# Row maxima by blocks of 32 queries, and other makers and orders for the first projections

## The edit

The four masked and the other score matmuls of a unit, for the row maxima, take 32 queries of all four heads at once (a block) instead of 128 queries of one head. For this the stacked queries lie in the order block, head, query. In the masked chunk, block b needs only the key tiles up to b, so that its matmul and its reduction have 128(b + 1) columns; the two smallest blocks share a bank. The mask is now zero but for its last 128 columns, and a block reads its last columns. `w_low`, the low parts of w_kv and w_q, moves from VectorE to GpSimd. The first two projections do their passes with the high weights first (`early`), before the fourth tile is transposed, and the passes with the low weights after. The second norm goes over in three parts instead of two, the first gate matmuls wait for the high part of the normed rows alone and take the low part last, and the banks of the first gate and up products are chosen by which are free. The slots in AT are new almost throughout.

```diff
@@ -54,67 +55,69 @@
...
 GAP = 16
-AFTER_A = 26
+EARLY_ITEMS = 2
+AFTER_A = 29
...
-    "xn": (0, 0, 6, 6, 13, 17, 22, 26),
-    "xt": (0, 0, 0, 0, 1, 2, 6, 9),
...
-    "projection": (0, 0, 0, 0, 0, 2, 6, 9, 11, 15),
...
-    "rotated": (17, 17, 32, 32, 33, 44, 49, 49, 53, 53),
...
-    "w_q_hi": (9, 9, 10, 10),
-    "w_kv_lo": (0, 0, 0, 0),
-    "w_q_lo": (4, 5, 6, 10),
...
-    "c_xt": (70, 70),
...
+    "xn": (0, 3, 3, 4, 7, 9, 12, 22),
+    "xt": (0, 0, 0, 4, 5, 6, 7, 11),
...
+    "early": (0, 0),
+    "projection": (0, 4, 4, 4, 4, 6, 9, 12, 16, 18),
...
+    "rotated": (12, 21, 22, 25, 26, 39, 39, 48, 49, 51),
...
+    "w_q_hi": (4, 4, 4, 4),
+    "w_kv_lo": (2, 3, 4, 6),
+    "w_q_lo": (8, 12, 14, 14),
...
+    "c_xt": (69, 69, 70),
...
...
@@ -347,8 +350,20 @@
 
-        pieces = [(u, h, c) for u in range(UNITS) for h in range(REP) for c in range(unit(u)[0] + 1)]
+        pieces = []
+        for u in range(UNITS):
+            first = unit(u)[0] * BLOCKS
+            if first > 0:
+                pieces += [(u, False, ((b, 0, BANK, 0),)) for b in range(BLOCKS)]
+            pieces += [(u, True, ((3, first, 4 * P, 0),)), (u, True, ((2, first, 3 * P, 0),)),
+                       (u, True, ((1, first, 2 * P, 0), (0, first, P, 2 * P)))]
         C_PARTS = ((0, 0, KV_HEADS), (1, 0, 2), (1, 2, 3), (1, 3, 4))
+
+        C_NORM = ((0, 0, KV_HEADS), (1, 0, 2), (1, 2, 4))
+
+        def norm_parts(t):
+
+            return [n for n, part in enumerate(C_NORM) if part[0] == t]
 
...
@@ -360,9 +375,24 @@
 
+        def by_block(ap):
+
+            return ap.rearrange("p (b h q) -> p b h q", b=BLOCKS, q=STEP)
+
+        def by_head(ap):
+
+            return ap.rearrange("p (h b q) -> p b h q", b=BLOCKS, q=STEP)
+
+        def first_piece(u):
+            return min(n for n, (v, _, _) in enumerate(pieces) if v == u)
+
         def maxima_of(u):
 
-            return neg_part[u % 4][:].rearrange("p (h c) -> p h c", h=REP)
+            return neg_part[u % 4][:].rearrange("p (b c) -> p b c", b=BLOCKS)
+
+        def mask_by_max(n):
+
+            return pieces[n][1] and pieces[n][0] in MAX_MASKS
 
...
@@ -394,6 +424,21 @@
 
+        def xt_part(buf, n):
+
+            t, first, stop = C_NORM[n]
+            return buf[:].rearrange("p (c t) -> p c t", c=DC)[:, first:stop, t * P:(t + 1) * P]
+
+        def xt_scores(n):
+
+            _, first, stop = C_NORM[n]
+            return bank(item_bank("c_xt", n)).rearrange("p (c t) -> p c t", c=DC)[:, first:stop, :]
+
+        def strided(ap, n):
+
+            _, first, stop = C_NORM[n]
+            return ap.rearrange("p (k c) -> p k c", c=DC)[:, :, first:stop]
+
         def wo_chunk(buf, c):
...
@@ -506,6 +560,10 @@
                                        ALU.mult).then_inc(a_shift, 1)
+                for c in at("w_kv_lo", j):
+                    w_low(False, c)
+                for c in at("w_q_lo", j):
+                    w_low(True, c)
                 for n in at("k_lo", j):
...
@@ -538,15 +596,14 @@
                 n = last_piece(u)
-                c = pieces[n][2]
                 maximum = maxima_of(u)[:, :, 0]
-                if c > 0:
+                if unit(u)[0] > 0:
                     maximum = neg_max[u % 4][:]
                     pool.wait_ge(b_max, u - KV_HEADS + 1)
                 else:
                     pool.wait_ge(b_part_max, n + 1)
                 wait(pool, b_mt_ps, u - 3)
-                both = max_parts[u % 4][:].rearrange("p (h s) -> p h s", h=REP)
+                both = max_parts[u % 4][:].rearrange("p (b s) -> p b s", b=BLOCKS)
                 pool.tensor_copy(both[:, :, 0], maximum).then_inc(b_max_hi, 1)
...
@@ -607,7 +664,7 @@
                     act.wait_ge(b_qt_ps, u + 1)
-                    act.activation(q_stack[2 * u], bank(qt_bank(2 * u)), ACT.Copy).then_inc(b_qt_sb[0], 1)
+                    act.activation(by_block(q_stack[2 * u]), by_head(bank(qt_bank(2 * u))), ACT.Copy).then_inc(b_qt_sb[0], 1)
                 for n in at("xt_hi", j):
...
@@ -760,29 +810,26 @@
                                       ALU.subtract).then_inc(a_xt_lo, 1)
-                for c in at("w_kv_lo", j):
-                    w_low(False, c)
-                for c in at("w_q_lo", j):
-                    w_low(True, c)
                 for u in at("q_stacked_odd", j):
                     dve.wait_ge(b_qt_ps, u + 1)
-                    dve.tensor_copy(q_stack[2 * u + 1], bank(qt_bank(2 * u + 1))).then_inc(b_qt_sb[1], 1)
+                    dve.tensor_copy(by_block(q_stack[2 * u + 1]), by_head(bank(qt_bank(2 * u + 1)))).then_inc(b_qt_sb[1], 1)
 
             def row_maximum(n):
                 if n == 0:
                     dve.wait_ge(mask_dma, 32)
-
-                u, h, c = pieces[n]
-                if h == 0 and c == 0:
+                u, diagonal, segments = pieces[n]
+                if n == first_piece(u):
                     wait(dve, b_max_parts, u - 3)
                 dve.wait_ge(b_by_query, n + 1)
-                scores = bank(item_bank("piece", n))
-                if c == unit(u)[0]:
-                    dve.tensor_tensor_reduce(scores, scores, mask_q[:], -1.0, -MASKED, ALU.add, ALU.min,
-                                             maxima_of(u)[:, h:h + 1, c]).then_inc(b_part_max, 1)
-                else:
-                    dve.tensor_reduce(maxima_of(u)[:, h:h + 1, c], scores.unsqueeze(1), axis=AX_X,
-                                      op=ALU.max, negate=True).then_inc(b_part_max, 1)
+                for b, _, cols, at in segments:
+                    scores = bank(item_bank("piece", n), cols, at)
+                    maximum = maxima_of(u)[:, b:b + 1, 1 if diagonal and unit(u)[0] > 0 else 0]
+                    if diagonal:
+                        last = dve.tensor_tensor_reduce(scores, scores, mask_q[:, BANK - cols:], -1.0, -MASKED, ALU.add,
+                                                        ALU.min, maximum)
+                    else:
+                        last = dve.tensor_reduce(maximum, scores.unsqueeze(1), axis=AX_X, op=ALU.max, negate=True)
+                last.then_inc(b_part_max, 1)
 
...
@@ -885,15 +932,14 @@
                     moments(x, t, c_stats, c_mean)
-                for t in at("c_xn", s):
+                for n in at("c_xn", s):
+                    t = C_NORM[n][0]
                     dve.wait_ge(c_rstd, t + 1)
-                    dve.tensor_scalar(xn[t][:], bank(item_bank("c_proj", t)), mean_var[:, 2 * t:2 * t + 1], rstd[:, t:t + 1],
+                    dve.tensor_scalar(strided(xn[t][:], n), strided(bank(item_bank("c_proj", t)), n), mean_var[:, 2 * t:2 * t + 1], rstd[:, t:t + 1],
                                       ALU.subtract, ALU.mult).then_inc(c_xn, 1)
-                for t in at("c_xt_lo", s):
-                    dve.wait_ge(c_xt_hi, t + 1)
-                    dst, hi = (b[:].rearrange("p (c t) -> p c t", c=DC)[:, :, t * P:(t + 1) * P]
-                               for b in (xt_lo, xt_hi))
-                    dve.tensor_tensor(dst, bank(item_bank("c_xt", t)).rearrange("p (c t) -> p c t", c=DC), f32(hi),
+                for n in at("c_xt_lo", s):
+                    dve.wait_ge(c_xt_hi, n + 1)
+                    dve.tensor_tensor(xt_part(xt_lo, n), xt_scores(n), f32(xt_part(xt_hi, n)),
                                       ALU.subtract).then_inc(c_xt_lo, 1)
...
@@ -947,10 +993,14 @@
 
-            def split_product(dst, lhs, rhs, lhs_low_done=None, chunks=range(DC)):
+            def split_product(dst, lhs, rhs, lhs_low_done=None, chunks=range(DC), rhs_low_done=None):
 
                 passes = [(0, b, c) for c in chunks for b in range(2)] + [(1, 0, c) for c in chunks]
+                if rhs_low_done:
+                    passes = [(a, 0, c) for a in range(2) for c in chunks] + [(0, 1, c) for c in chunks]
                 for k, (a, b, c) in enumerate(passes):
+                    if rhs_low_done and k == 2 * len(chunks):
+                        pe.wait_ge(*rhs_low_done)
                     if lhs_low_done and k == 2 * len(chunks):
...
@@ -974,9 +1024,25 @@
                         keep_warm(WARM_TILES[n], warm[:, 0:P], warm)
+                for i in at("early", j):
+                    n = items_a[i][1]
+                    for a in range(2):
+                        pe.wait_ge((a_xt_hi, a_xt_lo)[a], n + 1)
+                        for c in range(DC):
+                            if a == 0:
+                                pe.wait_ge(w_hi_done[False], c + 1)
+                            pe.matmul(bank(proj_bank(i), 2 * KV), lhs_chunk((lhs_hi, lhs_lo)[a], n, c),
+                                      w_chunk(w_hi, False, c), start=a == 0 and c == 0, stop=False)
                 for i in at("projection", j):
                     own, n = items_a[i]
                     cols = D if own else 2 * KV
+                    if i < EARLY_ITEMS:
+                        for c in range(DC):
+                            pe.wait_ge(w_lo_done[own], c + 1)
```

(121 more changed lines are left out.)

69 lines of the change are left out of this document (10 added, 59 removed), and 6 rows, old and new, of the table AT.

## The computation

```python
h = layernorm(x)                       # x: 2 x 1024 x 512, f32
q, k, v = h @ wq, h @ wk, h @ wv       # 16 query heads, 4 key/value heads, 32 wide
q, k = rope(q), rope(k)
s = q @ k.T / sqrt(32); s[key > query] = -inf
x = x + (softmax(s) @ v) @ wo          # four query heads share one key/value head
h = layernorm(x)
g, u = h @ Wg.T, h @ Wu.T              # 4096 wide, Wg, Wu, Wd from 4-bit codes and block scales
x = x + (gelu(g) * u) @ Wd.T
```

## Where the time went without the edit

| what | us |
|---|---|
| time, median of 3 | 263.06 (262.97 to 263.21) |
| profiled execution, its own time | 262.86 |
| its span, slowest core (core 6) | 261.0 |
| spans, cores 0 to 3 | 243.1 to 243.5, mean granted clock 0.998 to 1.000 |
| spans, cores 4 to 7 | 260.4 to 261.0, mean granted clock 0.882 to 0.885 |
| TensorE busy on core 6 | 253.3 (97%) |
| GpSimd, VectorE, ScalarE busy on core 6 | 172.2, 194.0, 166.7 |

### Profiler output for the unedited kernel

The page is one execution under the profiler, slowest core; times in us unless marked ns, Lnnn a source line. Parts: engine busy times, 40 slices in busy tenths (PEclk is TensorE's granted clock), DMA queues, the critical chain, the costliest instruction groups (busy, mean ns, idle before and its releaser), DMA issues.

```text
span 261.0 us, 4627 instructions; the slowest of 8 cores (243.1 to 261.0 us)
## 1 busy us (share of the span) xinstructions
PE 253.3 (97%) x1634; PEld 212.5 (81%) x1634; DVE 194.0 (74%) x349; ACT 166.7 (64%) x252; POOL 172.2 (66%) x162
## 2 busy tenths in 40 slices
PE   8789999999999999999999999999999999999994
PEld 2479989677656666759999999999999999999983
DVE  3588787796677893577999769669888898863432
ACT  3676937666664477346886676677778877665320
POOL 7438634512127043543999989889999999999540
PEclk9998888888888888888888888889999999999999
DMA  7996930013000005005433551461365330000002
GB/s 171 308 306 180 279 123 3 0 43 120 0 3 0 1 3 162 0 3 161 139 86 108 152 150 47 128 163 48 114 163 152 85 116 12 4 0 3 0 0 80
DMA packets 7350, 23.59 MB, mean 90 GB/s; under 512 B 928, under 2 KB 1056, under 8 KB 7072
## 3 DMA queue, kind: packets, MB, share of 16 engines
q1 hardware_dynamic: 7328, 23.30, 30.8%
HBM read 22.77 MB, written 0.52 MB: 89 GB/s over the span
## 4 chain that ended last, share of the span: by engine, by line
PE 85%; DVE 4%; issue 3%; DMA 3%; POOL 2%; ACT 1%; POOLq 1%; SPq 0%; DVEq 0%
PE psum L956 42%; PE psum L1147 16%; PE psum L1058 8%; PE psum L1013 5%; PE psum L1033 5%; DMA x_keys<-in_x_keys 3%; PE psum L944 2%; PE psum L1002 2%; PE psum L1038 1%; PE psum L966 1%; POOL dn_lo L535 1%; PE psum L1084 1%; PE psum L1075 1%; PE psum L973 1%; POOLq L123 1%
## 5 line engine op out<-in xcount | busy, mean ns | idle before, releaser
L535 POOL TENSOR_TENSOR gu_lo<-w,gu_hi 128x1024 fp32r<-128x1024 f32 x32 | 76.8, 2419 | 20.1 <-ACT gu_hi L650 19.9
L956 PE MATMUL psum<-q_stacks,gu_hi 128*128 128x256 f32 x512 | 73.5, 289 | 0.0
L956 PEld LDWEIGHTS psum<-q_stacks,gu_hi 128*128 128x128 f32 x512 | 69.0, 202 | 1.7 <-DVE q_stacks L896 0.5
L650 ACT ACTIVATE gu_hi<-w 128x1024 fp32r<-128x1024 f32 x32 | 33.8, 1058 | 13.9 <-PE psum L956 7.7
L956 PE MATMUL psum<-q_stacks,gu_lo 128*128 128x256 f32 x256 | 42.0, 289 | 0.0
L535 POOL TENSOR_TENSOR dn_lo<-w,dn_hi 128x1024 fp32r<-128x1024 f32 x16 | 38.6, 2414 | 1.2 <-ACT dn_hi L650 1.2
L956 PEld LDWEIGHTS psum<-q_stacks,gu_lo 128*128 128x128 f32 x256 | 36.4, 202 | 0.0
L853 DVE TENSOR_TENSOR w<-values,psum 128x1024 f32<-128x1024 fp8e5 x28 | 33.9, 1212 | 0.5 <-ACT psum L644 0.5
L665 ACT ACTIVATE probs<-psum 128x512 f32<-128x512 f32 (+1 forms) x40 | 21.0, 549 | 14.2 <-PE psum L1033 5.8
L922 DVE SCALAR_TENSOR_TENSOR y_buf<-y_buf,psum 128x512 f32<-128x512 f32 x16 | 11.0, 687 | 24.7 <-ACT y_buf L711 24.7
L1147 PE MATMUL psum<-dn_hi,act_hi 128*128 128x512 f32 x64 | 26.1, 408 | 0.2 <-POOL act_lo L581 0.2
(11 more groups left out here) (116 smaller groups left out, 460.9 us busy)
## 6 DMA issues: line engine op xcount, KB each, us to landing
codes<-in_codes SPq DMA_DIRECT2D x16, 768.0 KB, 6.1
gu_s<-in_gu_scales SPq DMA_DIRECT2D x16, 256.0 KB, 3.1
x_keys<-in_x_keys SPq DMA_DIRECT2D x8, 256.0 KB, 9.2
w_raw<-in_wq SPq DMA_DIRECT2D x1, 1024.0 KB, 10.7
wo_raw<-in_wo SPq DMA_DIRECT2D x1, 1024.0 KB, 7.5
w_raw<-in_wkv SPq DMA_DIRECT2D x1, 512.0 KB, 6.6
x_own<-in_x_own SPq DMA_DIRECT2D x1, 512.0 KB, 10.0
out<-x_own SPq DMA_DIRECT2D x2, 256.0 KB, 2.0
```

The lines of the kernel that those rows point to most:

```text
L535: pool.tensor_tensor(low_part_of(q, m), weight_slot(q, m)[:], f32(high_part(q, m)), ALU.subtract).then_inc(w_lo_part, 1)
L650: act.activation(high_part(q, m), weight_slot(q, m)[:], ACT.Copy).then_inc(w_hi_part, 1)
L956: mm = pe.matmul(dst, lhs(a, c), rhs(b, c), start=k == 0 and c == 0, stop=k == len(passes) - 1 and c == DC - 1)
```

## On the chip

Faster: a run takes 7.1% less time than it did.

The kernel after took 244.64 us (median of 6, 243.93 to 262.32) against 263.08 us (median of 6, 262.71 to 263.62). The ratio is 0.9288 (95% interval 0.9255 to 0.9321). All six executions of the kernel before lay at 263 us, and in the profiled one all four cores of a die ran at a granted clock of 0.81 for most of the time, while five of the six of the kernel after had no such core, so that the ratio holds the clock as well as the work. In a later comparison of executions without such a core on both sides, the ratio was 0.9919 (0.9889 to 0.9950).

A forecast was written before the change was run, and what follows sets the result against it. It took TensorE at a 0.81 clock to bound attention and nearly full GpSimd the feed-forward part. Attention 2.5, start 0.8 less 0.5, and hand-over 1.2 summed to 4.0 us saved: 259.0 us, range 256.0 to 262.6.

The forecast's parts named there:

- The page's slowest core runs from 20 us at a granted clock of 0.81: Opening step: TensorE has work in all ten microseconds from 50 to 60, and attention's waits go matmul to matmul.
- The strongest case against the change: Start: GpSimd's low parts of w_q and key rotations queue up, keys and queries 5 us late, 264.5 us; slower given 0.13.
- Attention: Four masked score matmuls per unit shrink from 512 to 512, 384, 256, 128 columns: 3.4 us in eight units, 2.5 counted.
- Start: First projections no longer wait for all four transposes or low parts, 0.8 us less; GpSimd's slower low parts, plus 0.5 us.
- Hand-over: Last transposes to first gate matmul: low part no longer holds the gate back, a tile goes over in halves, 1.2 us less.
- The feed-forward part keeps its length: From about 124 to 240 us GpSimd is nearly full; the part only begins earlier, so earlier savings reach the end whole.

## Review

### Why the prediction was wrong

The prediction said 259.0 us, 256.0 to 262.6. Measured were 244.64 us, from 263.08 us.

**The main cause.** About 16 to 18 of the 18.4 us are the granted clock, not work. In the profile of the kernel before, cores 4 to 7 ran at 0.81 of full speed from 18 us until about 178 us and spanned 260.9 us (median), while cores 0 to 3, the same program at full clock, spanned 243.3 us. In the profile of the kernel after no core fell to 0.81, and the eight spanned 240.6 to 242.3 us. In later comparisons 24 of 49 executions of the kernel before had cores at about 0.88 in the mean, and over all comparisons 1 of 12 of the kernel after; with such cores the kernel before took 262.8 to 264.7 us, without 246.2 to 248.3 us. With none on either side the change was worth 0.8% (ratio 0.9919, 0.9889 to 0.9950).

**The step that failed** was the first one: "The page's slowest core runs from 20 us at a granted clock of 0.81", and from there every term was taken off 263 us, as if the clock belonged to the kernel. The row was read rightly; that the after kernel would have the same clock was an assumption never stated and given no chance. The profile held the warning: the four cores of the other die ran the same instructions at 0.998 to 1.000 and were 17.6 us shorter. The way beyond the range was in view, the span of those cores less the forecast's own 4.0 us, plus the 1.9 us around a span: 243.3 - 4.0 + 1.9 = 241.2 us (with the 2.3 us measured, 242.9). The strongest case against the change that the prediction named, 5 us later keys and queries, was put at 264.5 us; by its own terms it is 259.0 + 5 = 264.0 us.

Nor did the sum hold at the clock that it assumed. The one execution of the kernel after in which two cores had a mean clock of about 0.89 took 262.32 us, 0.8 us less than the kernel before where 4.0 us were forecast. It is a single one; with the row maxima alone changed, three such executions took 261.3 to 261.9 us, beside 262.8 to 263.4 us.

**What kept the clock up.** With only the order of TensorE's first work changed in the kernel before (high passes of two projections ahead, the fourth transposition behind the first projection) none of 12 executions lost the clock, where the kernel before beside it lost it in 14 of 22. With only the low parts moved to GpSimd, 4 of 8 lost it; with only the row maxima by blocks, 3 of 8 beside 7 of 13 on the same chip. So that order alone keeps the clock up in the kernel before, and as part of the whole change it is the likeliest source of the 16 us; that it does the same in the new slots is not shown, as the kernel after without the high passes ahead ran only four times, without a lost clock, on a chip where the kernel before lost it in only 3 of 14. Apart from the lost clock that order costs time (248.73 us, ratio 1.0067), partly as TensorE runs dry at 16 to 18 us and then has a short stretch at 0.50 on most cores. Why that order keeps the clock from 0.81 is open. A busier start was expected to lose it more often; with seven more fill-in matmuls between the first transpositions the kernel before lost it in 3 of 12, beside 14 of 22, which is not more.

**The terms of the sum**, on a core at full clock in both kernels, came to 2.3 us (243.2 to 240.9 us) where 4.0 us were forecast:

- Attention, 2.5 us forecast for shorter masked matmuls, priced at the lower clock: right within its accuracy. The last product with wo ended 2.12 us earlier; with the row maxima alone changed the first gate matmul started 1.7 us earlier, and that kernel took 0.9928 (0.9902 to 0.9953) of the kernel before, nearly all that the whole change brings without a lost clock.
- Start, 0.8 us gained and 0.5 us lost forecast: mis-sized, though what came of it is hidden. The first projection did begin 1.0 us earlier, but the first scores for the maxima began 3.2 us later (34.3 against 31.1 us), as GpSimd made w_q's low parts at 1.26 us each between turning keys. Attention absorbed it. Taking the high passes ahead of the first projections out of the kernel after left it at 244.56 us, so nothing of their worth as work can be seen. The danger that the prediction named, that low parts and key rotations queue up on GpSimd, was real as a delay of 3 us, and did not reach the end.
- Hand-over, 1.2 us forecast: 0.02 us (5.70 to 5.68 us from the end of the wo product to the first gate matmul). The wait for the low part was gone as foreseen, 0.70 us, but ScalarE made a 1.05 us high part of a down weight before it came to the high parts of the second tile's two halves.
- The feed-forward part keeps its length because GpSimd is nearly full: right on a core at full clock, 137.55 and 137.4 us, where GpSimd's work makes up over 90% of the chain of waits. On the slow core of the page, from which it was read, the part took 144.4 us and 88% of its chain of waits were matmuls: there it was TensorE, and not GpSimd, that set its length.

The Trainium skill, "TensorE: Matmul & The Clock Gate", in the section "Part 1: The HAM clock gate", describes a peak-current limiter that takes the clock of a whole die to 13/16 and holds it while the load lasts. The level agrees with the 0.81 of this trace. The extent does not: most executions of the kernel before with such cores had two of a die at a mean of 0.885 and the other two at 0.98 to 1.0, and in the profiled one the clock came back at about 178 us with TensorE still busy. By its advice to budget 1.95 GHz for sustained dense matmuls on all cores, the kernel after would have stayed near 260 us (an estimate: 263.1 us less 2.3 us / 0.81); one of its 12 executions did stay up there, at 262.32 us, and 11 did not.

### What to carry to other kernels

Before a forecast, compare the cores that run the same program: if some run at full clock and others do not, the time has two likely values, and the change may move the kernel from one to the other, whatever it is worth as work. Price the terms on a core with full clock, find on each kind of core which engine sets the length of a stage, and say beside the sum with what chance the lower clock stays. A small change of order in the first 20 us can be worth more than all the columns saved later (here about 16 us against 2); run such a kernel often enough to count, as four or five executions cannot tell 3 in 14 from none.

### What the runs showed of the hardware

- The clock falls to 0.81 mostly for pairs of cores. Of the 14 executions of the kernel before with a fall in the last comparison, 13 had exactly two cores at about 0.885 (0 and 1, 2 and 3, 4 and 5, or 6 and 7) and one had 0 to 3; in an earlier comparison two had 0, 1, 4 and 5. In the profile of before it was all four of a die.
- In the kernel before the fall cost about 16 us each time (246.2 to 248.3 us without, 262.8 to 264.7 us with it). In other kernels two cost more: 267.7 us with more fill-in (two cores at 0.86, two at 0.955) and 277.86 us with the low parts by VectorE (all four of a die at 0.814 to 0.872). It is not tied to one chip: 3 of 14 executions on chip 13, 7 of 13 and 14 of 22 on chip 9.
- One to six of the eight cores had a mean clock near 0.993 in most executions of the kernels before (46 of 49) and after (11 of 12). In the profiles such a core has a short stretch at 0.50 (1.2 GHz): from 12 to 15 us on core 0 of the kernel after, from 18 us on in another of its executions. It cost a core about 1.4 us of span (242.3 against 240.9 us). With seven more fill-in matmuls of 512 columns between the first transpositions 10 of 12 executions had no such core, of the kernel before beside them only 2 of 22, and yet the time stayed the same (0.9991, 0.9956 to 1.0026).
